# Branching between the general and the short attention ahead of the experts

**Profile.** How to read it: one execution, slowest core, us unless ns; L and a number is a source line. 1 busy time by engine, 2 the same in 40 slices (tenths; PEclk the granted TensorE clock), 3 DMA queues, 4 the chain that set the end, 5 groups by cost and what they waited for, 6 DMA issues and landing times.

```text
span 700.8 us, 8971 instructions
## 1 busy us (share of the span) xinstructions
PE 646.9 (92%) x3149; PEld 363.7 (52%) x3156; DVE 331.7 (47%) x981; ACT 253.9 (36%) x369; POOL 72.9 (10%) x75
## 2 busy tenths in 40 slices
PE   3999999999998888999997899999999998899997
PEld 1666666666666555666664533334334334255443
DVE  4334233103005673222644978677987986412100
ACT  0111111111112332332232456654755764753321
POOL 0000000000002002444412000000030030012000
PEclk9999999999999999999999999999999999999999
DMA  8992401503000212341325512031331002200500
GB/s 311 358 366 91 144 0 61 196 0 112 16 1 30 74 57 93 142 130 60 121 62 147 145 32 83 3 102 42 84 93 53 2 2 62 61 1 0 179 32 30
DMA packets 47889, 62.73 MB, mean 90 GB/s; under 512 B 8768, under 2 KB 40738, under 8 KB 47330
## 3 DMA queue, kind: packets, MB, share of 16 engines
q1 hardware_dynamic: 45122, 55.65, 24.8%
q0 software_dynamic: 2720, 6.50, 3.0%
HBM read 44.03 MB, written 11.49 MB: 79 GB/s over the span
## 4 chain that ended last, share of the span: by engine, by line
PE 73%; DVE 16%; issue 4%; DMA 3%; ACT 2%; POOL 0%; SPq 0%; DVEq 0%; POOLq 0%; ACTq 0%
PE ps L569 13%; PE ps L580 13%; DVE arena L1997 6%; PE ps L1023 6%; PE ps L1082 4%; PE ps L791 4%; PE ps L761 4%; PE ps L872 4%; PE ps L1067 4%; PE ps L880 3%; PE ps L842 2%; PE ps L733 2%; PE ps L828 2%; PE ps L890 2%; PE ps L1085 1%
## 5 line engine op out<-in xcount | busy, mean ns | idle before, releaser
L1997 DVE TENSOR_REDUCE arena<-ps 128x1 f32<-128x416 f32 x256 | 145.1, 585 | 30.5 <-PE ps L1023 27.6
L1406 ACT ACTIVATE arena<-ps 128x1024 f32<-128x1024 f32 (+1 forms) x112 | 104.8, 964 | 67.2 <-PE ps L1067 49.5
L569 PE MATMUL ps<-xnT,arena 128*128 128x512 f32 x208 | 101.9, 615 | 0.9 <-DVE xnT L1525 0.9
L580 PE MATMUL ps<-arena 128*128 128x256 f32 x416 | 99.8, 384 | 0.0
L580 PEld LDWEIGHTS ps<-arena 128*128 128x128 f32 x416 | 80.7, 194 | 33.7 <-issue 25.0
L1215 ACT ACTIVATE arena<-ps 128x512 f32<-128x512 f32 x52 | 31.0, 597 | 175.9 <-PE ps L569 175.9
L1023 PE MATMUL ps<-arena 97*128 97x416 bf16 x256 | 82.0, 345 | 11.2 <-issue 4.7
L1023 PEld LDWEIGHTS ps<-arena 97*128 97x128 bf16 x256 | 23.7, 96 | 92.7 <-DVE arena L1997 35.8
L1067 PE MATMUL ps<-arena 100*128 100x512 bf16 x192 | 56.8, 379 | 2.2 <-DMA arena<-arena 1.5
L1525 DVE COPY xnT<-ps 128x512 f32<-128x512 f32 x16 | 10.4, 686 | 100.8 <-PE ps L542 100.8
L569 PEld LDWEIGHTS ps<-xnT,arena 128*128 128x128 f32 x208 | 39.9, 195 | 30.7 <-issue 28.5
(11 more groups left out here) (232 smaller groups left out, 731.3 us busy)
## 6 DMA issues: line engine op xcount, KB each, us to landing
arena<-in_W SPq DMA_DIRECT2D x16, 512.0 KB, 10.0
arena<-in_ctxT SPq DMA_DIRECT2D x4, 1664.0 KB, 7.7
arena<-in_ctxN SPq DMA_DIRECT2D x4, 1664.0 KB, 12.8
arena<-arena SPq DMA_DIRECT2D x48, 128.0 KB, 2.7
arena<-last_k_parts SPq DMA_DIRECT2D x48, 104.0 KB
last_k_parts<-arena SPq DMA_DIRECT2D x24, 104.0 KB, 1.8
x_tok<-in_x SPq DMA_DIRECT2D x4, 512.0 KB, 9.3
xn_rows<-xn SPq DMA_DIRECT2D x4, 512.0 KB, 5.6
```

The source lines that it names most:

```text
L569: ins = pe.matmul(ps[:, 4 + k % 2, :], ctxT_s[:, b % 2, c, f * P:f * P + P], xnT[:, c, S * b:S * b + S], start=(c == 0), stop=(c == KC - 1))
L580: ins = pe.matmul(ps[:, b % 2 * 2 + t // 2, t % 2 * D:t % 2 * D + D], hid[:, (k - 2) % 4, t * P:t * P + P], ctxN_s[:, b % 2, f, :], start= ...
L1406: act.activation(pexp2[:, u % 4, 0:n, :], ps[:, 2 + 2 * (u % 2):2 + 2 * (u % 2) + n, :], ACT.Exp).then_inc(f_pe, 1)
L1997: dve.tensor_reduce(cmax2[:, h, j:j + 1], ps[:, banks.place(key), 0:KF], AX.X, ALU.max).then_inc(banks.is_taken(key), 1)
```

**Timings so far.**

- median of 3 runs: 701.31 us (698.91 to 703.43)
- the profiled execution's own time: 702.61 us
- its span: 700.8 us
- TensorE products busy: 646.9 us (92%)
- VectorE busy: 331.7 us (47%)
- ScalarE busy: 253.9 us (36%)
- GpSimd busy: 72.9 us (10%)
- chain that ended last: PE 73%, DVE 16%, issue 4%, DMA 3%, ACT 2%

**Task.**

```python
# 1. attention without softmax over 1601 context rows
x = x + gelu(layernorm(x) @ ctx.T) @ ctx
# 2. eight experts: each expert takes the 256 tokens with its highest probability,
#    every token ends with one expert
probs = softmax(layernorm(x) @ Wg)
x = x + gate * (gelu(xt @ W1[e]) @ W2[e])      # e = tok2exp[token]
# 3. attention with 16 heads, a bias by relative position and a mask over the context
q, k, v = ...
scores = q @ k.T + rel_bias[bucket(k_pos - q_pos)]
scores = where(mask, scores, -1e9)
x = x + softmax(scores) @ v @ Wo.T
# 4. one expert per batch, chosen by the last row
x = x + 0.3 * (ffn(layernorm(x), W1[sel], W2[sel]) @ Wo + bo)
```

**Patch.** On every engine the code of the experts becomes a function `experts()`, which both ways call as their first step, so that the code stands in the program twice and the branch comes before it. TensorE loads `near` earlier, just ahead of its wait for the last residual, and branches right behind `last_product(LAST - 1)`; the token list's products, eleven fillers and the first transposes move into the ways with the experts, and four fillers ahead of the list are gone. ScalarE branches behind the same `last_product`, VectorE behind the list of slots, GpSimd ahead of its first token loads, the DMA queue behind the first key rows. What is computed, and the order of the work on each engine apart from the branch, stay the same.

```diff
 (TensorE)
             for c in range(2):
                 last_keys(c)
+            pe.wait_ge(s_list, 1)
+            near = pe.value_load(lst_i[0:1, 33:34], min_val=0, max_val=NC - 1)
             pe.wait_ge(s_res, 4)
             keep_busy(6)
...
             last_rest(LAST - 1)
             last_product(LAST - 1)
-            keep_busy(4)
-            pe.wait_ge(s_exp8, 3)
-            for t in range(NT):
...
-            keep_busy(11)
-
             def block_transposes():
...
-            pe.wait_ge(s_list, 1)
-            near = pe.value_load(lst_i[0:1, 33:34], min_val=0, max_val=NC - 1)
-            pe.wait_ge(s_slot, 1)
-            first_pairs = pe.value_load(be_i[0:1, NBLK:NBLK + 1], min_val=1, max_val=PAIRS - LAST_PAIRS)
-            pe.wait_ge(s_w12, 16 * 2 * E)
-            pe.wait_ge(s_xsb, 32)
-            block_transposes()
...
-            with pe.Fori(0, first_pairs) as i:
-                expert_pair(i, -1)
-            for s in range(LAST_PAIRS):
-                expert_pair(first_pairs + s, s)
-            pe.wait_ge(s_expd, 1)
+            def experts():
+
+                pe.wait_ge(s_exp8, 3)
+                for t in range(NT):
+                    if t == NT // 2:
+                        keep_busy(1)
+                    if t % (NT // 2) == 0:
+                        pe.wait_ge(s_oh, t // (NT // 2) + 1)
+                    ins = pe.matmul(ps[:, 1, 0:2 * IDX], pos_b[:, t, :], tok_b[:, t, :, :].rearrange("p a b -> p (a b)"),
+                                    start=(t == 0), stop=(t == NT - 1), skip_group_check=True)
+                ins.then_inc(s_ohp, 1)
+                pe.wait_ge(s_ekp, KC * B)
+                pe.wait_ge(s_ev, 2 * B)
+                keep_busy(11)
+                pe.wait_ge(s_slot, 1)
+                first_pairs = pe.value_load(be_i[0:1, NBLK:NBLK + 1], min_val=1, max_val=PAIRS - LAST_PAIRS)
+                pe.wait_ge(s_w12, 16 * 2 * E)
+                pe.wait_ge(s_xsb, 32)
+                block_transposes()
+                with pe.Fori(0, first_pairs) as i:
+                    expert_pair(i, -1)
+                for s in range(LAST_PAIRS):
+                    expert_pair(first_pairs + s, s)
+                pe.wait_ge(s_expd, 1)
...
             def general_way():
+                experts()
                 pe.wait_ge(s_qp, KC)
...
             def fast_way():
+                experts()
                 banks = fast_banks
...
 (ScalarE)
             last_product(LAST - 1)
-            act.wait_ge(s_slot, 1)
-            for i in range(2):
-                act.wait_ge(s_ekst[i], 48 * KC * B // 2)
-            first_pairs = act.value_load(be_i[0:1, NBLK:NBLK + 1], min_val=1, max_val=PAIRS - LAST_PAIRS)
+            near = act.value_load(lst_i[0:1, 33:34], min_val=0, max_val=NC - 1)
+            n = act.value_load(lst_i[0:1, 32:33], min_val=1, max_val=B * NC)
...
+            def experts():
+
+                act.wait_ge(s_slot, 1)
...
+                act.wait_ge(s_eyc, first_pairs * 2 + 2 * LAST_PAIRS)
+                act.sem_inc(s_expd, 1)
...
 (VectorE)
+            def experts():
+
+                for j in range(2):
+                    dve.wait_ge(s_xsTr, j + 1)
+                    dve.tensor_copy(xsT[:, j, :, :].rearrange("p k n -> p (k n)"), ps[:, 6 + j, 0:KC * P]).then_inc(s_xsT, 1)
+                first_pairs = dve.value_load(be_i[0:1, NBLK:NBLK + 1], min_val=1, max_val=PAIRS - LAST_PAIRS)
+                with dve.Fori(0, first_pairs) as i:
+                    expert_pair(i, -1)
...
 (the DMA queue's engine)
-            sp.wait_ge(s_slot, 1)
-            first_pairs = sp.value_load(be_i[0:1, NBLK:NBLK + 1], min_val=1, max_val=PAIRS - LAST_PAIRS)
             sp.wait_ge(s_list, 1)
             near = sp.value_load(lst_i[0:1, 33:34], min_val=0, max_val=NC - 1)
...
+            def experts():
+
+                sp.wait_ge(s_slot, 1)
+                first_pairs[0] = sp.value_load(be_i[0:1, NBLK:NBLK + 1], min_val=1, max_val=PAIRS - LAST_PAIRS)
...
+                query_ones(0, slice(0, HH), f_ones[0])
+                queries(0, 0)
+                sp.wait_ge(s_expd, 1)
...
 (GpSimd)
+            def experts():
+
+                pool.wait_ge(s_xnst, 16 * B)
+                pool.wait_ge(s_zero, 16 * 2)
+                pool.wait_ge(s_idx0, 1)
+                for j in range(2):
+                    load_tokens(j, idx[:, j:j + 1])
...
+                with pool.Fori(0, first_pairs) as i:
+                    expert_pair(i, -1)
+                for s in range(LAST_PAIRS):
+                    expert_pair(first_pairs + s, s)
...
```

More of the change, by code:

```diff
@@ L1285, in expert_pair @@
                         query_part(0, 2, 1, QUERY_BANKS[0][1])
[L1287 to L1296, removed]
+            def experts():
+                act.wait_ge(s_slot, 1)
+                for i in range(2):
+                    act.wait_ge(s_ekst[i], 48 * KC * B // 2)
+                first_pairs = act.value_load(be_i[0:1, NBLK:NBLK + 1], min_val=1, max_val=PAIRS - LAST_PAIRS)
+                with act.Fori(0, first_pairs) as i:
+                    expert_pair(i, -1)
[3 more added lines that the diff above has]
+                act.sem_inc(s_expd, 1)
             def norm(b, k, roots=None, tiles=range(TB)):
@@ L1702, in _ @@
             dve.scalar_tensor_tensor(be_i[:, NBLK:NBLK + 1], half_i[:, 3:4], float(-LAST_PAIRS), half_i[:, 2:3], ALU.add, ALU.max).then_inc(s_slot, 1)
[L1704 to L1707, removed]
             def expert_pair(i, s):
@@ L1736, in first_norm @@
                 dve.sem_inc(s_lnst, 1)
[L1738 to L1757, removed]
+            def experts():
[5 more added lines that the diff above has]
+                    expert_pair(i, -1)
+                for s in range(LAST_PAIRS):
+                    if s == 3:
+                        first_norm(1)
+                    expert_pair(first_pairs + s, s)
+                    if s == 0:
+                        add_answers(0)
+                        dve.wait_ge(s_moe, 1)
+                        norm_stats(0)
+                    if s == 1:
+                        norm_roots(0)
+                        first_norm(0)
+                        add_answers(1)
+                    if s == 2:
+                        dve.wait_ge(s_moe, 2)
+                        norm_stats(1)
+                        norm_roots(1)
+                tp[0] += KC
+                dve.wait_ge(s_expd, 1)
             def add_all_experts():
@@ L2231, in store_rows @@
                     sp.dma_start(a["out"][P * lo:P * lo + 2 * P, :].rearrange("(t p) d -> p t d", p=P), x_tok[:, lo:lo + 2, :]).then_inc(s_out, 16)
+            first_pairs = [None]
+            def experts():
+                sp.wait_ge(s_slot, 1)
+                first_pairs[0] = sp.value_load(be_i[0:1, NBLK:NBLK + 1], min_val=1, max_val=PAIRS - LAST_PAIRS)
+                for i in range(2):
+                    sp.wait_ge(s_ekst[i], 48 * KC * B // 2)
+                    sp.wait_ge(s_evst[i], 16)
+                sp.wait_ge(s_ysd, first_pairs[0] + 1)
+                sp.sem_inc(s_turn, 1)
+                for lo, s_half in ((0, s_gat[0]), (TB // 2, s_gat2)):
+                    sp.dma_start(yg[:, lo:lo + TB // 2, :], yt_d[lo * P:(lo + TB // 2) * P, :].rearrange("(t p) d -> p t d", p=P)).then_inc(s_half, 16)
+                sp.dma_start(yg[:, TB:2 * TB, :], yt_d[S:2 * S, :].rearrange("(t p) d -> p t d", p=P)).then_inc(s_gat[1], 16)
+                query_ones(0, slice(0, HH), f_ones[0])
+                queries(0, 0)
+                sp.wait_ge(s_expd, 1)
             def general_way():
+                experts()
                 sp.wait_ge(f_ones[0], 16 * 2)
@@ L2316, in fast_way @@
                 sp.wait_ge(f_rows[0][1], 16 * TERMS)
-                sp.wait_ge(s_ysd, first_pairs + (LAST_PAIRS + 1))
+                sp.wait_ge(s_ysd, first_pairs[0] + (LAST_PAIRS + 1))
                 for half in range(2):
@@ L2333, in fast_way @@
                     store_rows(fast_banks, b)
[L2335 to L2345, removed]
             with sp.If(near > 0):
@@ L2366, in store_answers @@
                                         y_s[:, j, :], None).then_inc(s_ys, 16)
[L2368 to L2377, removed]
             def expert_pair(i, s):
@@ L2389, in expert_pair @@
                 pool.sem_inc(s_ysd, 1)
[L2391 to L2398, removed]
+            def experts():
[4 more added lines that the diff above has]
+                    load_tokens(j, idx[:, j:j + 1])
+                pool.wait_ge(s_slot, 1)
+                first_pairs = pool.value_load(be_i[0:1, NBLK:NBLK + 1], min_val=1, max_val=PAIRS - LAST_PAIRS)
+                pool.wait_ge(s_xsTr, 2)
+                for j in range(2):
+                    load_tokens(j, idx[:, 2 + j:3 + j])
+                with pool.Fori(0, first_pairs) as i:
+                    expert_pair(i, -1)
+                for s in range(LAST_PAIRS):
+                    expert_pair(first_pairs + s, s)
+                for i in range(2):
```

(3 more changed lines are left out.)

**Forecast.** The path was taken to run through the experts (TensorE, ScalarE, VectorE), then over a branch. About 5 us won behind them less 3 us lost ahead gave about 2 us net: 699.2 us, range 696 to 703.5.

**Effect.** New time over old: 0.9967, so close to no change.

The kernel after takes 698.64 us (median of 20 runs, 696.95 to 702.30) against 701.29 us before (20 runs, 698.91 to 703.43). The ratio is 0.9967, 95% interval 0.9955 to 0.9978, or 1.5 to 3.2 us won. The profiled execution has a span of 697.6 us against 700.8 us.

A forecast was written before the change was run, and what follows sets the result against it.

The forecast's parts named there:

- The gain behind the experts: Between last expert answer and attention: first score product about 4.1 us sooner, about 1 us more by clock, about 5 us.
- the gain reaches the end: Behind the experts: all of the attention lies behind the gain of about 5 us, so it should reach the end.
- The loss ahead of the experts: At the token list: TensorE's branch of some 4.3 us starts it 2.5 us later; some 3 us pass into the experts.
- The lower clock in the list: Token list ahead of the experts: at the lower clock it ends perhaps 0.5 us later still.
- the other engines hide their early branch: Ahead of the experts: VectorE, ScalarE, GpSimd and the DMA queue have idle time to hide the branch, TensorE hardly.
- the late stall: Branch behind the experts: 4.28 us of pure issue in the chain of waits, with no engine, transfer or semaphore named.
- The strongest way to the other side: Ahead of the experts: code fetch and low clock cost TensorE 6 us or more, giving about 704 us; no separate chance.
- the price of a branch: At the early branch, ahead of the experts: a branch was taken to cost TensorE some 4.3 us.

**Why the prediction was right.**

The main cause: the change takes a jump over the code of the general attention out of the stretch between the experts and the short attention, where TensorE and VectorE both stood still for it, and puts it ahead of the experts, where only TensorE loses by it and has to wait for part of that time anyway. That the engines wait there for code is borne out by the profile's DMA queues of the kind "instruction": in about six us from the last expert answer on they move eight packets in the kernel before and none in the kernel after, and from 262 to 272 us, ahead of the experts, two before and eight after. Behind the experts 5.63 us are won (from the last expert answer to the first query product of the attention 9.68 us before, 4.05 us after), ahead of them 2.56 us are lost (from the start of the last value products to the first expert product 11.91 us before, 14.47 us after). The medians differ by 2.65 us (701.29 to 698.64 us; ratio 0.9967, interval 0.9955 to 0.9978), against 3.07 us by these two stretches of the trace. 699.2 us was forecast, with a range of 696 to 703.5 us, and within 1% at 0.90. The gain was forecast a little too small and the loss a little too large, so the forecast of about 2 us net lies below the measured 2.65.

**The gain behind the experts, forecast as 4.1 us of standstill and about 1 us of clock.** Right: the first score product moved from 4.33 us to 0.11 us after the last expert answer (4.22 us), and another 1.41 us were won by the first query product, because TensorE no longer restarts at a granted clock of 0.50. That the clock is this second part was shown with ten fillers put at the late branch of the kernel before: the first score product came as late as ever (4.52 us), at the full clock, the first query product came 1.22 us earlier, and the kernel took 698.95 us, about as little as the whole change. That the gain reaches the end was right too: from the first query product to the end it is 321.9 us before and 322.3 us after. The Trainium skill (TensorE: Matmul & The Clock Gate, the part on the HAM clock gate) says that an idle array falls back to 1.2 GHz; the trace agrees with 0.50 of the full clock behind the standstill.

**The loss ahead of the experts, forecast as some 3 us.** Right in kind, a little too large. The list of tokens was to start 2.5 us later, by a stall as long as the late one; it started 1.73 us later, since TensorE stood idle for 3.49 us and not for 4.3, and would have waited 1.75 us of that for VectorE's marks in any case, as the changed kernel with the general way and every branch left out showed. The lower clock in the list cost 0.50 us, as forecast. The fillers behind the list took 7.01 us instead of 5.00 us, but only 0.33 us of this reached the first expert product: in the kernel before, the engine waited 0.97 us for the tokens at that place and then 1.23 us ahead of the first expert product; after the change it waits for no tokens there, and 0.72 us ahead of the first expert product.

**That the other engines hide their early branch.** Right. With TensorE alone put back behind the experts and the other four branching early, the first expert product came 11.93 us after the start of the last value products, against 11.91 us in the kernel before; the early branches of the four cost nothing. That kernel took 701.38 us, so without TensorE's part next to nothing is won (0.26 us at the first query product).

**That the late stall was told as TensorE's.** This step was incomplete, though it didn't change the sum, because the change moves every engine. With TensorE alone branching early its first score product came 0.11 us after the last answer, but VectorE's first instruction came 4.19 us after it, and TensorE waited 3.03 us for VectorE's reduce. Of the 5.63 us only 0.77 us were won, 2.14 us were lost ahead of the experts, and the kernel took 701.98 us. The chain of waits names one engine, and behind it stood a second one with as long a stall. The chain also named no transfer there, but the DMA queues of the kind "instruction" show some: two packets of q8, which move with TensorE's branch, and six of q14, which move with that of the others.

**The strongest way to the other side, an early branch of 6 us or more and 704 us.** It didn't come to that: only 1.74 us of the idle time were the branch's own, the clock was back at 1.00 by 273 us, ahead of the first pair (its first eight products took 3.70 us, against 3.69 us before), and the reloading of query rows held nothing back, since the first query product came 5.63 us earlier.

**What the forecast took as given was the price of a branch, whichever way it goes.** The runs showed that it belongs to the jump. With the short way, which is the one taken, put right behind the branch, so that the engines go straight on, the early gap is 1.75 us, as in the kernel without a branch, the first expert product comes 11.80 us after the start of the last value products, from 262 to 272 us two packets of instructions are moved instead of eight, and the kernel takes 695.89 us (ratio to before 0.9933, interval 0.9909 to 0.9958). How much of the code between matters to the jump was not tried, nor was turning the ways round with the branch left behind the experts; whether the move is then needed at all stays open.

**What to carry to other kernels.**

Put the way that is usually taken right behind a branch, so that the engines go straight on and the other way pays the jump: here the branch moved and turned round took 695.89 us, moved alone 698.64 us, against 701.29 us before. A branch that must jump belongs where every engine that the next step needs has idle time, and all of those engines have to be moved together. Fillers ahead of the branch run during the jump and can keep TensorE's clock up: ten of them at the late branch, and nothing else, took 698.95 us. That is no rule: with eight at the early branch the clock held through the list and fell right behind it, in the first expert products (one run, 700.26 us).

**What the runs showed of the hardware that was not expected.**

A jump over a whole way doesn't cost the engines equally: in the kernel before, TensorE came back 4.33 us after the last answer, VectorE 4.07 us (its first instruction at 373.32 us), and the DMA queue's engine 2.78 us (372.03 us). Jumps back in the experts' loop cost nothing visible: in the kernel after, the first products of the pairs in the loop stand at 285.20, 293.67 and 302.14 us, 8.47 us apart, and those of the written-out pairs at 328.79 and 337.24 us, 8.45 us apart.

The same pause of TensorE was followed by both clocks. With 1.75 us of idle time ahead of the list, the changed kernel with the general way and every branch left out fell to a granted clock of 0.50 at 267 to 270 us (the eleven fillers behind the list, 22 passes, took 6.68 us), while the changed kernel with the short way right behind the branch stayed at 1.00 (5.00 us for the same fillers).
